# A new order of the work in one step of a six-layer attention and feed-forward part

**Profile.** The page is one execution under the profiler, slowest core; times in us unless marked ns, Lnnn a source line. Parts: engine busy times, 40 slices in busy tenths (PEclk is TensorE's granted clock), DMA queues, the critical chain, the costliest instruction groups (busy, mean ns, idle before and its releaser), DMA issues.

```text
span 2727.5 us, 60696 instructions
## 1 busy us (share of the span) xinstructions
PE 2121.9 (78%) x25646; PEld 1279.0 (47%) x25646; DVE 1346.8 (49%) x3229; ACT 970.9 (36%) x1580; POOL 429.6 (16%) x134
## 2 busy tenths in 40 slices
PE   4969886998997875496777777877777787777776
PEld 1436533553333344132555555555555455555545
DVE  6551255334334442456555555555555555555553
ACT  0423332221221222042444444444544444454443
POOL 0000000000000002202323232222223222223230
PEclk9989867987997776598888888898988888988988
DMA  7001000000000002010000000000000000000000
GB/s 206 1 16 31 16 1 17 24 24 1 1 1 31 1 1 74 20 52 1 2 2 25 18 3 17 15 14 2 25 18 3 17 12 16 2 25 18 2 2 9
DMA packets 45061, 52.23 MB, mean 19 GB/s; under 512 B 5248, under 2 KB 38992, under 8 KB 43776
## 3 DMA queue, kind: packets, MB, share of 16 engines
q1 hardware_dynamic: 43776, 46.32, 5.6%
q0 software_dynamic: 1024, 2.10, 0.3%
HBM read 44.67 MB, written 3.74 MB: 18 GB/s over the span
## 4 chain that ended last, share of the span: by engine, by line
PE 60%; DVE 17%; ACT 12%; issue 8%; DMA 1%; POOL 1%; SPq 1%; DVEq 0%; ACTq 0%; POOLq 0%
ACT arena L1124 5%; PE single L681 4%; PE double L1618 4%; PE single L1408 4%; PE mixed L819 3%; PE double L711 3%; PE mixed L845 3%; PE double L1449 3%; PE double L728 3%; PE mixed L1476 2%; PE single L1404 2%; PE mixed L852 2%; DVE small L952 2%; DVE arena L947 2%; ACT arena L1094 2%
## 5 line engine op out<-in xcount | busy, mean ns | idle before, releaser
L1197 POOL TENSOR_TENSOR arena<-arena 128x2048 f32<-128x2048 f32 x48 | 217.6, 4534 | 915.2 <-DVE arena L943 915.2
L1833 DVE TENSOR_REDUCE mx<-single 128x2 f32<-128x512 f32 (+1 forms) x320 | 208.1, 664 | 181.1 <-PE single L1408 178.4
L2115 ACT ACTIVATE arena<-double 128x1024 f32<-128x1024 f32 (+1 forms) x160 | 148.5, 982 | 303.1 <-PE double L1457 303.1
L942 DVE TENSOR_TENSOR arena<-single,arena 128x512 f32<-128x512 f32 x192 | 132.3, 689 | 246.5 <-ACT arena L1094 239.0
L681 PE MATMUL single<-arena 128*128 128x512 f32 x384 | 222.6, 674 | 5.4 <-DVE arena L943 4.5
L1124 ACT ACTIVATE arena<-double 32x1024 f32<-32x1024 f32 x192 | 194.5, 1013 | 3.8
L1201 POOL TENSOR_TENSOR arena<-arena 128x2048 f32<-128x2048 f32 x48 | 172.6, 3617 | 77.4 <-DVEq L954 77.4
L1210 POOL DMA_INDIRECT slots_in<-arena x16 | 15.5, 971 | 1040.6 <-DVEq L1980 1036.0
L784 PE MATMUL mixed<-arena 128*64 128x160 f32 (+1 forms) x1536 | 133.6, 316 | 30.6 <-ACT arena L1124 30.2
L1094 ACT ACTIVATE arena<-single 128x512 f32<-128x512 f32 x192 | 111.9, 595 | 112.6 <-PE single L681 112.0
L1408 PE MATMUL single<-arena 32*128 32x256 bf16 (+1 forms) x640 | 142.4, 311 | 11.3 <-DVEq L1826 5.9
(11 more groups left out here) (289 smaller groups left out, 3974.7 us busy)
## 6 DMA issues: line engine op xcount, KB each, us to landing
arena<-in_w SPq DMA_DIRECT2D x32, 256.0 KB, 3.2
arena<-relb_line SPq DMA_DIRECT2D x2, 3072.0 KB, 21.8
arena<-in_l_wqkv SPq DMA_DIRECT2D x6, 1024.0 KB, 5.4
arena<-in_l_wqkv SPq DMA_DIRECT2D x6, 512.0 KB, 4.3
arena<-in_l_wo SPq DMA_DIRECT2D x6, 512.0 KB, 3.8
arena<-in_w SPq DMA_DIRECT2D x16, 176.0 KB
arena<-in_l_w SPq DMA_DIRECT2D x6, 384.0 KB, 3.1
arena<-in_cb SPq DMA_DIRECT2D x1, 2016.0 KB
```

Of the source, the lines that this page charges most:

```text
L1197: gp.tensor_tensor(t1[:, j, :], t1[:, j, :], t2[:, j, :], ALU.add).then_inc(pool_step, 1)
L1833: v.tensor_reduce(mx[:, qt, 2 * hp:2 * hp + 2], bank[i % 2].rearrange("p (h k) -> p h k", h=2)[:, :, seen_keys(p, qt)], AX.X, ALU.max).the ...
L2115: a_(probs[:, s, 2 * d:2 * d + 2, :].rearrange("p k (h q) -> p (k h) q", h=2)[:, :, queries], double[d][:].rearrange("p k (h q) -> p (k h) ...
```

**Starting point.**

| quantity | value |
|---|---|
| median of three runs | 2722.7 us (2719.4 to 2730.42) |
| the profiled execution's own time | 2729.65 us |
| its span in the profile | 2727.5 us |
| TensorE busy | 2121.9 us (78%) |
| VectorE busy | 1346.8 us (49%) |
| ScalarE busy | 970.9 us (36%) |
| GpSimd busy | 429.6 us (16%) |
| chain that ended last, by engine | PE 60%, DVE 17%, ACT 12%, issue 8% |

**Task.**

```python
DIM = 128; DEPTH = 6; HEADS = 16; DIM_HEAD = 64; WINDOW = 32; QK_SCALE = 8.0
...
def attn_layer(x, Wqkv, qs, ksc, Wo):
    b, n, _ = x.shape
    qkv = x @ Wqkv
    q, k, v = jnp.split(qkv, 3, -1)
    sh = lambda t: t.reshape(b, n, HEADS, DIM_HEAD).transpose(0, 2, 1, 3)
    q, k, v = (sh(q), sh(k), sh(v))
    q = l2norm(q) * qs
    k = l2norm(k) * ksc
    freqs, scale = rotary_tables(n)
    cos, sin = (jnp.cos(freqs), jnp.sin(freqs))
    q = q * cos * scale + rotate_half(q) * sin * scale
    inv = 1.0 / scale
    k = k * cos * inv + rotate_half(k) * sin * inv
    out = local_attention(q, k, v)   # softmax over a window of 64 keys
    out = out.transpose(0, 2, 1, 3).reshape(b, n, INNER)
    return out @ Wo

def ffn_layer(x, g, bln, W1, b1, W2, b2):
    mu = x.mean(-1, keepdims=True)
    var = ((x - mu) ** 2).mean(-1, keepdims=True)
    xn = (x - mu) / jnp.sqrt(var + 1e-05) * g + bln
    hg = xn @ W1 + b1
    a, gate = jnp.split(hg, 2, -1)
    return a * jax.nn.gelu(gate, approximate=False) @ W2 + b2
for i in range(DEPTH):
    x = attn_layer(shift_tokens(x), Wqkv[i], q_scale[i], k_scale[i], Wo[i]) + x
    x = ffn_layer(shift_tokens(x), ln_g[i], ln_b[i], W1[i], b1[i], W2[i], b2[i]) + x
```

**Patch.** On TensorE, ScalarE and VectorE the order within a step is another. All eight chunks of the next step's queries and keys come before the values; the waits in the middle have other work between them. The first two chunks of the next values and the two halves of the denominators go between the values. Two waits on the exponentials (`p3_ready`) are set to fit. On VectorE the norms stay ahead of the reciprocals, the reduction of the second half's squares goes ahead of the last product, and the feed-forward's bias (`feed_bias`) becomes a function of its own. The arithmetic is the same. The diff, with the last lines that only repeat the split of the bias cut:

```diff
--- before.py
+++ after.py
@@ -642,9 +642,6 @@
         spread_bank = [M[0], M[1], F, bank[1]]
 
 
-        PROJECT_BESIDE = {0: 5, 2: 6, 3: 7}
-
-
         score_tiles = [(E0, E1), (E2, F)]
 
         def head_slot(i, u):
@@ -687,9 +684,11 @@
                     j, c = k // 2, k % 2
                     if k == 0:
                         if not is_first(n):
-                            pe.wait_ge(p3_ready, ONE + 8 * n)
+                            pe.wait_ge(p3_ready, ONE + 8 * n - 4)
                         pe.wait_ge(wv_loaded, 16 * l + 16)
                         pe.wait_ge(xs_ready, ONE + n + 1)
+                    if k == 2 and not is_first(n):
+                        pe.wait_ge(p3_ready, ONE + 8 * n)
                     if k == 3:
                         pe.wait_ge(pj_mul, ONE + 8 * n + 7)
                     mm(v_bank[k], xsT[:, j * P:j * P + P], wv[:, 512 * c:512 * c + 512], start=True,
@@ -788,6 +787,8 @@
             def denominators(n, part):
 
 
+                if part == 0:
+                    pe.wait_ge(p3_ready, ONE + 8 * n + 8)
                 for u in range(2):
                     for kt, (q0, q1, c0) in enumerate(((0, 160, 0), (P, S, 160))):
                         for k in range(4):
@@ -856,50 +857,64 @@
             def step(l, b, n):
                 (lb, bb), (la, ba) = before(l, b), after(l, b)
                 with_feed, with_next = not is_first(n), not is_last(n)
+
+                def project(*chunks):
+                    if with_next:
+                        for k in chunks:
+                            project_qk(la, n + 1, k)
+
+                def value_chunks(*chunks):
+                    if with_next:
+                        project_v(la, n + 1, chunks)
+
+                def hidden(c):
+                    if with_feed:
+                        feed3(lb, n - 1, c)
+
                 if with_next:
                     turn_x(ba, n + 1)
-                turn(n, range(4))
+                turn(n, (0,))
                 if with_feed:
                     feed1(bb, n - 1)
-                if with_next:
-                    project_qk(la, n + 1, 0)
-                turn(n, range(4, 8))
+                turn(n, range(1, 4))
+                project(0)
+                turn(n, range(4, 7))
+                project(1)
+                turn(n, (7,))
                 maxima(n, 0)
-                if with_next:
-                    project_qk(la, n + 1, 1)
                 maxima(n, 1)
                 if with_feed:
                     feed2(n - 1)
+                project(2)
+                hidden(0)
+                hidden(1)
                 scores(n, 0)
-                if with_feed:
-                    feed3(lb, n - 1, 0)
-                    feed3(lb, n - 1, 1)
+                project(3)
                 turn_maxima(n)
-                if with_next:
-                    project_qk(la, n + 1, 2)
-                if with_feed:
-                    feed3(lb, n - 1, 2)
+                hidden(2)
                 shifts(n, 0)
+                project(4, 5)
                 scores(n, 1)
-                shifts(n, 1)
-                if with_next:
-                    project_qk(la, n + 1, 3)
-                    project_qk(la, n + 1, 4)
                 if with_feed:
                     feed4(n - 1)
-                for i in range(8):
-                    if i == 1 and with_feed:
-                        pe.wait_ge(rf_done, n + 3)
-                    values(n, i)
-                    if with_next and i in PROJECT_BESIDE:
-                        project_qk(la, n + 1, PROJECT_BESIDE[i])
-                for part in range(2):
-                    denominators(n, part)
-                if with_next:
-                    project_v(la, n + 1, range(2))
+                project(6)
+                shifts(n, 1)
+                project(7)
+                values(n, 0)
+                if with_feed:
+                    pe.wait_ge(rf_done, n + 3)
+                values(n, 1)
+                values(n, 2)
+                value_chunks(0, 1)
+                values(n, 3)
+                denominators(n, 0)
+                values(n, 4)
+                values(n, 5)
+                denominators(n, 1)
+                values(n, 6)
+                values(n, 7)
                 spread_reciprocals(n, with_next)
-                if with_next:
-                    project_v(la, n + 1, range(2, 4))
+                value_chunks(2, 3)
                 combine(l, n)
 
 
@@ -992,6 +1007,8 @@
                 dve.wait_ge(ft_psum, ONE + n)
                 normalise(fn, xf, 1e-5)
                 dve.sem_inc(fn_ready, 1)
+
+            def feed_bias(b):
                 link(v.tensor_tensor(r[:, 2 * b:2 * b + 2, :], r[:, 2 * b:2 * b + 2, :],
                                      lrow_b[:, None, :].broadcast_to([P, TB, D]), ALU.add))
 
@@ -1037,21 +1054,34 @@
                     feed_norm(bb, n - 1)
                 if with_next and b == 3:
                     tables(la)
+
+                def products(*chunks):
+                    if with_next:
+                        for k in chunks:
+                            multiply(n + 1, k)
+
+                if with_feed:
+                    feed_bias(bb)
+                products(0, 1)
                 maxima(n, 0)
                 maxima(n, 1)
+                if with_feed:
+                    feed_gate(n - 1, 0)
                 negate(n)
-                for k in range(8):
-                    if with_next:
-                        multiply(n + 1, k)
-                    if with_feed:
-                        if k in (1, 2, 3):
-                            feed_gate(n - 1, k - 1)
-                        if k == 4:
-                            feed_add(lb, bb, n - 1)
-                    if with_next and k == 4:
-                        squares(n + 1, 0)
+                products(2, 3)
+                if with_feed:
+                    feed_gate(n - 1, 1)
+                    feed_gate(n - 1, 2)
+                products(4, 5)
+                if with_feed:
+                    feed_add(lb, bb, n - 1)
+                if with_next:
+                    squares(n + 1, 0)
+                products(6)
                 if with_next:
                     squares(n + 1, 1)
+                products(7)
+                if with_next:
                     norms(n + 1)
                 reciprocals(n)
                 combine(b, n)
...
@@ -1139,37 +1170,45 @@
 
             def step(l, b, n):
                 with_feed, with_next = not is_first(n), not is_last(n)
+
+                def squares(*chunks):
+                    if with_next:
+                        for k in chunks:
+                            square(n + 1, k)
+
+                def gelu(c):
+                    if with_feed:
+                        feed_gelu(n - 1, c)
+
                 if with_next:
                     shift_x(n + 1)
-                evacuate(n, range(4))
-                if with_next:
-                    square(n + 1, 0)
-                evacuate(n, range(4, 8))
-                if with_next:
-                    square(n + 1, 1)
+                evacuate(n, range(8))
+                squares(0, 1)
                 if with_feed:
                     feed_in(n - 1)
-                    feed_gelu(n - 1, 0)
-                    feed_gelu(n - 1, 1)
+                squares(2)
+                gelu(0)
+                gelu(1)
+                squares(3)
                 shift_maxima(n)
-                if with_next:
-                    square(n + 1, 2)
-                if with_feed:
-                    feed_gelu(n - 1, 2)
+                gelu(2)
                 if is_first(n):
                     act.wait_ge(p3_zero, ONE + 1)
                 act.wait_ge(sp_done, ONE + 4 * n)
-                for m in range(4):
-                    probabilities(n, 0, m)
-                if with_next:
-                    square(n + 1, 3)
-                    square(n + 1, 4)
-                for i in range(4):
-                    probabilities(n, 1, i)
-                    numerators(n, i)
-                    if with_next and i in PROJECT_BESIDE:
-                        square(n + 1, PROJECT_BESIDE[i])
-                for i in range(4, 8):
+                probabilities(n, 0, 0)
+                squares(4)
+                probabilities(n, 0, 1)
+                squares(5)
+                probabilities(n, 0, 2)
+                probabilities(n, 0, 3)
+                squares(6, 7)
+                probabilities(n, 1, 0)
+                numerators(n, 0)
+                probabilities(n, 1, 1)
+                numerators(n, 1)
+                probabilities(n, 1, 2)
+                probabilities(n, 1, 3)
+                for i in range(2, 8):
                     numerators(n, i)
                 if with_next:
                     project_v(n + 1)
```

More of the change, by code:

```diff
@@ L1076, in last_dve @@
                 feed_gate(LAST, c)
+            feed_bias(3)
             feed_add(DEPTH - 1, 3, LAST)
```

**Estimate beforehand.** TensorE was taken to set most of a step, waiting twice for the next projection. A gain of 4.4 us over 23 steps, 101 us, was rounded to 105: 2722.7 - 105 = 2618 us, range 2545 to 2690.

**Effect.** The edit saved 6.6% of the run time.

With the change the kernel takes 2544.07 us (median of four runs, 2536.19 to 2545.93) beside 2721.05 us before (median of four): a ratio of 0.9342, with a 95% interval of 0.9307 to 0.9377, or 177 us less. The profiled execution took 2544.35 us.

What follows compares the result with a forecast made beforehand.

Steps and rivals of the forecast that it cites:

- TensorE waits 3.83 us ahead of the second feed-forward product: First wait of a six-layer step: VectorE's products and gate are late after ScalarE's late square; 3.3 us estimated as gained.
- GpSimd's sum still holds up the norms after the change: End of the next projection: GpSimd's 4.54 us sum still follows the last product and holds up VectorE's norm.
- The last product, and with it the reciprocal, comes 4.4 us earlier per step: Next projection's end, order followed: last product, norm's end and reciprocal about 4.4 us earlier, 101 us over 23 steps.
- TensorE still idles some 4 us ahead of the spread: Second wait, for the reciprocal: TensorE's idle time, 5.51 us before the change, stays at some 4 us.
- Without GpSimd's hold the time would be near 2540 us: Rival at the norm: denominators set the reciprocal instead, some 8 us per step earlier, near 2540 us; no separate chance given.
- The way to the other side: Scores and shifts: TensorE waits more than the 4.4 us won, say 5.5 per step, ending near 2748 us; slower 0.08.

**Why the prediction was right in its direction and wrong in its size.**

The main cause of the 177 us is that the next step's projection gets through its circle (projection on TensorE, square on ScalarE, product on VectorE) 8.0 us earlier in a step: its fourth product starts 18.3 us into a step instead of 26.2, its sixth 24.0 instead of 34.1, and its last 31.4 instead of 39.4. In the old order the fourth square and all behind it stood behind four exponentials (4.13 us) on ScalarE, and the sixth product behind the feed-forward's addition and a reduction (2.29 us) on VectorE. In the new order the fourth square stands ahead of the exponentials, the fifth and sixth between them, and the sixth product ahead of that addition.

That the squares' order is needed is shown: with those squares alone put back in the changed kernel, the fourth, sixth and last product start at 25.8, 29.9 and 39.4 us, and the kernel takes 2725.43 us, as long as the kernel before (2722.49 us beside it). It is not enough: in the old order, with the feed-forward's third gate and the last three projections already moved, the squares brought only 14 us (2568.94 to 2554.59 us), since the sixth product still stood behind the addition and the reduction. With that product moved too, the kernel took 54 us less (2500.34 us), and GpSimd's second sum began at 32.9 us, beside 32.7 us in the changed kernel. How the 177 us split between the two in the changed kernel isn't shown: the sixth product alone was not put back there, and in the run with the squares put back TensorE's new order, with the sixth projection ahead of the second scores, may add to the loss.

- *TensorE waits 3.83 us ahead of the second feed-forward product because a square comes late behind four exponentials, and the change fills that wait.* Right. The wait fell from 84.1 us in all (3.7 us per step, where 3.3 were put as gained) to nothing. That it is only one effect of the late squares is what the prediction didn't see.
- *GpSimd's sum still holds up the norms after the change.* Right. The VectorE operation that is held up, a 128x64 one, has a median of 4.53 us, and of 0.195 us once the sum waits for the norms; with that one edit the changed kernel took 2414.02 us. The Trainium skill, page "SBUF — State Buffer", section "Who interferes with whom", says that VectorE in a mode that uses two ports and GpSimd exclude one another for a whole instruction, and that a reduction isn't affected. This case agrees, though no run here shows the mode itself: the held operation ends with GpSimd's sum (1744.81 and 1744.75 us), and with the reduction put back behind the last product, so that it ran beside such a sum, it kept its 2.28 us.
- *The last product, and with it the reciprocal, comes 4.4 us earlier per step; 4.4 x 23 = 101 us.* This is the step that failed: the term is too small by almost half. GpSimd's second sum, which the last product releases, began 8.1 us earlier (40.8 to 32.7 us, means of 22 steps), the reciprocal 8.3 us earlier, and that gave 177 us. The prediction put 3.3 us for the wait that is filled, and reached 4.4 us by following the order by hand. With that wait alone removed from the old kernel, by the third gate put ahead of the fourth product, the sum began 4.8 us earlier and the kernel took 103 us less, about what was predicted; but there the fourth product stayed at 26.2 us, and 41.6 us of the wait came back as waits for products. In the changed kernel the products themselves come earlier, the fourth by 7.9 us and the sixth by 10.1.
  Of the 3.7 us between 4.4 and 8.1, 1.7 us come from the choice of the step. The step that was read was shorter than most: its sum began at 38.9 us (1750.85 - 1711.96), where the mean was 40.8, while the same step of the changed kernel is near its mean (32.5 us, or 1689.11 - 1656.59, and 32.7). In that step the sum moved by 6.4 us. The other 2.0 us were missed in following the step, and where is not settled. The second feed-forward product, which fell from 2.71 to 1.60 us, can explain little of it: in the changed kernel the addition that needs it began 0.7 us after it had ended, so that 1.1 us more would, by an estimate, have delayed VectorE by 0.4 us. With 8.0 us in place of 4.4 the sum is 8.0 x 23 = 184 us, or 2722.7 - 184 = 2539 us.
- *TensorE still idles some 4 us ahead of the spread.* Nearly right: 5.3 us per step (121.6 / 23), as before (122.9 / 23).
- *Without GpSimd's hold the time would be near 2540 us.* The measured 2544 us is close to that only by chance, for the hold is still there. Without it, with the sum made to wait for the norms, the kernel took 2414.02 us, also because TensorE's clock then stayed high: the stretch from the reciprocal to the step's end took 8.6 us and not 11.1.
- *The way to the other side: TensorE waits in the scores and shifts.* It didn't happen. In the scores and shifts of the changed kernel TensorE waits for no other engine; it has 6.9 us of idle time there in all, for which the profile shows no releaser.

**What to carry to other kernels.**

Where a buffer goes around several engines (here projection, square, product), price a move by when the last round of the circle ends, and not by the idle time of one engine: a wait that is removed alone can come back at the next link (here 41.6 of 84.1 us). Read such a chain over all steps, since one step can be shorter than the mean, and take no duration from a stretch that runs at a lowered clock if the change removes the idle time ahead of it. Look at what a long GpSimd operation runs beside: making it wait, with one semaphore, for the short VectorE operations that others wait for took 130 us off this kernel.

**What the runs showed of the hardware.**

TensorE's idle time was paid twice. Behind 3.8 us of idle time the granted clock was 0.56 over the next 3.9 us, and a product took 2.71 us; with work put into that time it took 1.50 us, at a clock of 1.00. Behind 5.4 us of idle time the stretch to the end of a step took 9.2 us at a granted clock of 0.71; behind 1.9 us it took 6.8 us at 1.00. So an edit that shortens such a wait can gain more than the wait: with the last three projections alone moved ahead of the values, the reciprocal came 2.7 us earlier in a step, and the stretch behind it took 2.3 us less.

VectorE was held up by GpSimd: a 128x64 operation of 0.195 us lasted 4.53 us when it began just behind a GpSimd sum of 4.54 us, and in the timeline it stands as busy and not as waiting. A reduction of 2.28 us beside such a sum kept its duration.
